# The output bias written into the output banks by ScalarE, and late groups' products in used-up places

## The chip, the cores and the metric

One Trainium2 chip; the kernel runs on 1 core. The metric is the device time of one execution in microseconds (us), lower is better. TensorE (PE, with its weight loads as PEld), VectorE (DVE), ScalarE (ACT), GpSimd (POOL) and the DMA queue of SyncE (SPq) each work through a fixed list of instructions and meet at semaphores.

## The reference

For `x` of 16 x 512 tokens with 128 features (8192 tokens):

```python
xn = (x - mean) / sqrt(var + 1e-5)                  # per token
q, k, v = xn @ w_q + b_q, xn @ w_k + b_k, xn @ w_v + b_v
# 16 heads of 8; each token attends to 7 neighbours (-3..+3) of its sequence
p = softmax(q . k_window / sqrt(8))                 # out of the sequence: -inf
attn = (sum_k p_k v_k) @ w_o + b_o                  # b_o is the output bias
g, e = top2(xn @ Wg.T + bg); g = softmax(g)         # 2 of 8 experts, rank 64
ffn = sum_i g_i * 2 * gelu(xn @ W1[e_i].T) @ W2[e_i].T
out = x + attn + ffn
```

All is float32. A product that needs full precision is made of three products of high and low parts (`f32r` operands).

## The kernel before

**Tiling.** Each of the 128 partitions holds 64 consecutive tokens. They are worked on in 8 groups `t` = 0..7 of 8 tokens a partition, and a group in two halves `h` = 0, 1 of 4 tokens. The stretch of the program that finishes group `t` is called body `t` (`body(t)` on each engine; group 0's is written out). The order of the work is written out by hand for each engine, and every wait is an explicit semaphore.

**Buffers.** `KV` in SBUF is one long array of places of 128 values: query rows of token slots from place 0, value rows from place `V0` = 24 + slot, key rows from `K0` = 51 + slot, so the values and keys of later groups overwrite what is not needed any more, and in late groups the first places are used up. `prod[h]` holds 7 x 512 values a partition: first the products of a half's queries with its 7 windows of keys, later the probabilities times the 7 windows of values. The PSUM banks are `front[0..1]`, `qbank[0..1]` (queries, then scores), `chain[0..1]` (small transposes, attention sums) and `ybank[0..1]` (the output of half 0 and 1: bias, then experts, then attention).

**What each engine does in body `t`, in its order.**

- TensorE: `attention_out(t-1, 1)` (sums the 7 weighted windows by transposes into `chain[1]`, L1240; for groups 2 to 5 it takes windows 2 to 6 first, L1260, then one window in which GpSimd has added window 1 to 0, L1264), `project_out(t-1, 0)` (times `w_out` into `ybank[0]`, L1271), `scores_T(t)` (L1178), `project_out(t-1, 1)`, `scores(t)` (L1188), `gates_T(t+1)` (L1236), `project(t+2)` (8 positions of three products of 392 columns, through three banks in turn; position j waits until ScalarE has emptied position j-3, L1130), `experts_out(t, 0)` and `(t, 1)` (L1196 bias, L1199 experts), `hidden(t+1)` chunks 0 to 5 (L1223), `attention_out(t, 0)`, `hidden(t+1)` chunks 6, 7, `transposes(t+3)` (L1115).
- ScalarE: `transposed_in(t+2)` (L580), `gate_exp(t+1)` (L661), `attention_in(t-1, 1)` (L655), `output_in(t-1, 0)` (L677), `scores_in(t)` (L666), `output_in(t-1, 1)`, `gates_in(t+1)` (L632), `group_in(t+2)` positions 0 to 4 (L610, L612, L616), `exponentials(t, 0)` (L649), position 5, `exponentials(t, 1)`, positions 6, 7, `normalise(t+3)` (L563), then `hidden` (L626, gelu), `q_in(t+1, 0)` and `(t+1, 1)` (L643) and `attention_in(t, 0)` among the chunks.
- VectorE: `products(t, 0)` (L909), `low_part(t+2)` (L856), `products(t, 1)`, `scores(t)` (L917, L922), `scores_left(t)` (L931), `softmax(t)`, `weighted(t, 0)` (L975), `choose(t+2)`, `weighted(t, 1)`.
- GpSimd: `gated(t, 0)` (hidden values times gates, 4 chunks, L485; ahead of the last one `pair(t-1, 1)`, L473, for groups 2 to 5), `weigh(t+1)` (L451, L466: the gates of the next group, after `gate_exp`), `gated(t, 1)`, `result(t-1, 0)` and `(t-1, 1)` (adds the output to `X`, L442), `products_ahead(t+1)` (L499), `scale_group(t+4)`, `pair(t, 0)`.
- SyncE's queue: `store(t-1)` after `result(t-1, 1)` (L368), then the gates of group `t+1` to DRAM (L354), and, when they are there, back in four spread transfers (L363), for which `gated(t+1, 0)` waits.

VectorE's wait for the place of its products is

```python
if past(t, 1):
    dve.wait_ge(s_oT, 2 * t + h - 1)     # attention_out(t-1, h) has read prod[h]
```

At the end, `last_weighted(0)` and `(1)` give five parts; TensorE runs 30 transposes whose result nobody reads (`TAIL_WARM`, L1365) between `experts_out(7, 1)` and the first part's sum, and the sums, projections (L1359) and `last_result` (L1001) follow.

**The output bias.** `b_o` comes by DMA into two rows; GpSimd splits it into a high and a low row of `bias_r` (L526 to L529; the other rows are zero), VectorE fills `bias_r` with zeros and `ones_r` with ones (L763, L765), and `experts_out` starts each output bank with the product of `ones_r` and `bias_r`, one matmul of 512 columns in `f32r`.

Of the kernel before, what the change touches and what calls it, by code (L numbers as in the profile page):

```python
# [6 lines left out]
BATCH, SEQ, DIM = 16, 512, 128  # L7
# [6 lines left out]
P = 128  # L14
# [43 lines left out]
EARLY = 5  # L58
TURN_FIRST = 2
# [36 lines left out]
def attention_and_experts(nc, x, w_proj, b_proj, w1, wo, bo, w2, const, out):  # L96
# [6 lines left out]
    with ExitStack() as ctx:  # L103
# [20 lines left out]
        bias_r = sb("bias_r", [P, HD], f32r)  # L124
        ones_r = sb("ones_r", [P, P], f32r)
# [42 lines left out]

        early_at = [0, 0]
# [16 lines left out]
        bias_raw = early(0, 64, HD)  # L186
        bias_hi = early(1, 64, HD).bitcast(f32r)
# [50 lines left out]
        s_bias_hi = sem("s_bias_hi")  # L238
        s_bias_r = sem("s_bias_r")
# [81 lines left out]
        def _(sp):  # L321
# [12 lines left out]
            for row in (0, 32):  # L334
                sp.dma_start(bias_raw[row:row + 1, :], bass.AP(bo.tensor, 0, [[0, 1], [0, HALF], [1, DIM]]))\
                    .then_inc(s_bias, 16)
# [47 lines left out]
        def _(pool):  # L384
# [118 lines left out]
            def body(t):  # L503
# [13 lines left out]
                if PAIR_FROM <= t < PAIR_TO:  # L517
# [5 lines left out]
            pool.wait_ge(s_pow, 3)  # L523
            pool.wait_ge(s_bias, 16 * 2)
            pool.wait_ge(s_zero, 3)
            nc.gpsimd.tensor_copy(bias_r[0:1, :], bias_raw[0:1, :]).then_inc(s_bias_r, 1)  # L526
            nc.gpsimd.tensor_copy(bias_hi[32:33, :], bias_raw[32:33, :]).then_inc(s_bias_hi, 1)
            pool.wait_ge(s_bias_hi, 1)
            nc.gpsimd.tensor_tensor(bias_r[32:33, :], bias_raw[32:33, :], bias_hi[32:33, :].bitcast(f32),  # L529
                                    ALU.subtract).then_inc(s_bias_r, 1)  # L530
            pool.wait_ge(s_bias_r, 2)
# [15 lines left out]
        def _(act):  # L547
# [130 lines left out]

            def body(t, odd):
# [8 lines left out]
                scores_in(t)  # L688
                output_in(t - 1, 1)
                if active(t + 1):  # L690
                    gates_in(t + 1)
                if active(t + 2):
                    group_in(t + 2, range(0, 5))
                elif t + 2 == GROUPS:
                    halo_end_in()
# [43 lines left out]
            group_in(2, range(0, 5))  # L739
            exponentials(0, 0)  # L740
# [21 lines left out]
        def _(dve):  # L762
            nc.vector.memset(bias_r[:].bitcast(f32), 0.0).then_inc(s_zero, 1)  # L763
            nc.vector.memset(gates[:], 0.0).then_inc(s_zero, 1)
            nc.vector.memset(ones_r[:].bitcast(f32), 1.0).then_inc(s_zero, 1)  # L765
# [125 lines left out]
            def products(t, h):  # L891
# [12 lines left out]
                if past(t, 1):  # L904
                    dve.wait_ge(s_oT, 2 * t + h - 1)
# [4 lines left out]
                    prod[h][:, k:WINDOW, :], spread(qbank[h][:, 0:1], [0, WINDOW - k], [1, HD]),  # L910
# [505 lines left out]
```

## Time and profile before

| what | value |
|---|---|
| median of 3 runs | 268.66 us (268.64 to 269.27) |
| profiled execution, its own time | 269.89 us |
| its span in the profile | 268.1 us |
| TensorE matmuls / weight loads busy | 252.6 us (94%) / 232.4 us (87%) |
| VectorE busy | 243.7 us (91%) |
| ScalarE busy | 167.8 us (63%) |
| GpSimd busy | 187.1 us (70%) |
| chain that ended last, by engine | PE 71%, DVE 17%, ACT 9%, DMA 1% |
| granted TensorE clock | 1.00 of full speed in every stretch looked at |

The span runs from the first to the last instruction; the profiled execution's own time is 1.8 us longer. Matmuls overlap, so that the time one costs in a stream is the distance from its start to the next one's, not its duration. An engine that is nearly always busy may still not set the end: what does is read from the chain of waits and from who waits for whom.

### The profile page before, as it was taken

How to read it: one execution, taken by the hardware profiler on the slowest of the kernel's cores; microseconds unless marked ns; L12 is line 12 of the kernel's file. 1: busy time of each engine (PE TensorE's matmuls, PEld its weight loads, DVE VectorE, ACT ScalarE, POOL GpSimd, SP SyncE). 2: the span in 40 equal slices, each digit the busy share in tenths (PEclk: the TensorE clock that was granted, in tenths of full speed). 3: DMA queues.
4: the chain of work that ended last, by engine and by line, in shares of the span. 5: the costliest groups of instructions: out<-in, count | busy, mean ns of one | idle time of the engine just before them, and what ended most of it. 6: DMA issues, size and time to landing. Idle time of an engine off the chain costs nothing.

```text
span 268.1 us, 5144 instructions
## 1 busy us (share of the span) xinstructions
PE 252.6 (94%) x1824; PEld 232.4 (87%) x1824; DVE 243.7 (91%) x517; ACT 167.8 (63%) x444; POOL 187.1 (70%) x196
## 2 busy tenths in 40 slices
PE   3989987898999999999999999999999999999995
PEld 3577777787999889998999889988999999799984
DVE  4969998999999979999899989997999989979993
ACT  1299997585679575877578686967464654544111
POOL 2632309992699969997999799929995699549400
PEclk9999999999999999999999999999999999999999
DMA  6655385001931490169005920285025800590202
GB/s 228 211 158 158 96 200 104 2 0 43 211 68 76 133 189 4 49 152 196 1 4 128 213 57 0 92 204 107 1 84 146 169 2 17 157 212 13 81 0 78
DMA packets 13400, 27.12 MB, mean 101 GB/s; under 512 B 1080, under 2 KB 2751, under 8 KB 13375
## 3 DMA queue, kind: packets, MB, share of 16 engines
q1 hardware_dynamic: 12940, 26.15, 39.4%
q10 hardware_dynamic: 434, 0.65, 0.8%
q8 instruction: 14, 0.23, 0.4%
q14 instruction: 12, 0.09, 0.1%
HBM read 22.34 MB, written 4.46 MB: 100 GB/s over the span
## 4 chain that ended last, share of the span: by engine, by line
PE 71%; DVE 17%; ACT 9%; DMA 1%; issue 1%; ACTq 0%; DVEq 0%
PE ybank L1199 15%; PE front L1223 10%; PE chain L1240 8%; PE front L1130 7%; PE chain L1260 7%; PE chain L1178 5%; DVE qbank L917 4%; PE ybank L1271 3%; PE chain L1223 3%; DVE prod L975 3%; PE chain L1130 3%; DVE prod L909 2%; PE front L1115 2%; ACT hid L626 2%; DVE qbank L960 1%; DMA const_sb<-in_const_dram 1%
## 5 line engine op out<-in xcount | busy, mean ns | idle before, releaser
L485 POOL TENSOR_TENSOR hid<-hid,spread_gates 128x512 f32<-128x512 f32 x64 | 80.2, 1287 | 20.3 <-DMA spread_gates<-gates_dram 16.8
L975 DVE TENSOR_TENSOR prod<-qbank,KV 128x3584 f32<-128x3584 f32 (+2 forms) x19 | 62.1, 3292 | 0.0
L1199 PEld LDWEIGHTS ybank<-w_sb,hid 128*128 128x128 f32 x512 | 59.7, 192 | 0.7
L1199 PE MATMUL ybank<-w_sb,hid 128*128 128x128 f32 x512 | 59.7, 275 | 0.0
L909 DVE TENSOR_TENSOR prod<-qbank,KV 128x2560 f32<-128x2560 f32 (+1 forms) x16 | 47.3, 2955 | 8.9 <-PE chain L1264 5.7
L626 ACT ACTIVATE hid<-front 128x512 f32<-128x512 f32 x48 | 27.5, 594 | 13.4 <-PE front L1223 11.2
L499 POOL TENSOR_TENSOR KV<-KV 128x1024 f32<-128x1024 f32 x14 | 33.0, 2381 | 0.0
L917 DVE TENSOR_REDUCE qbank<-prod 128x320 f32<-128x2560 f32 (+1 forms) x8 | 23.7, 2960 | 0.2
L432 POOL TENSOR_TENSOR group_rstd<-group_rstd,const_sb 128x8 f32<-128x8 f32 (+1 forms) x6 | 8.6, 1431 | 21.3 <-DVE group_rstd L796 21.3
L1240 PE MATMUL chain<-const_sb,prod 128*128 128x128 f32 x189 | 22.1, 273 | 1.1 <-ACT gT L632 0.7
L1240 PEld LDWEIGHTS chain<-const_sb,prod 128*128 128x128 f32 x189 | 20.8, 141 | 2.4 <-ACT gT L632 1.1
L1223 PE MATMUL front<-x_hi,w_lo 128*128 128x512 f32 x48 | 20.7, 431 | 1.6 <-ACT logit L616 1.0
L1130 PE MATMUL front<-wp_lo,x_hi 128*128 128x392 f32 x48 | 17.1, 356 | 2.7 <-DVE x_lo L856 1.7
L610 ACT ACTIVATE KV<-front 128x256 f32<-128x256 f32 x48 | 18.7, 389 | 1.4 <-PE front L1130 1.4
L655 ACT ACTIVATE oT_sb<-chain 128x512 f32<-128x512 f32 x14 | 8.4, 599 | 17.7 <-PE chain L1240 9.6
L563 ACT ACTIVATE xn<-X,group_shift,group_rstd 128x127 f32<-128x127 f32 x48 | 19.1, 512 | 0.0
L1223 PE MATMUL front<-x_lo,w_hi 128*128 128x512 f32 x48 | 19.1, 398 | 0.0
L1223 PE MATMUL front<-x_hi,w_hi 128*128 128x512 f32 x48 | 18.9, 395 | 0.0
L1260 PE MATMUL chain<-const_sb,prod 128*128 128x128 f32 x160 | 18.8, 273 | 0.0
L1260 PEld LDWEIGHTS chain<-const_sb,prod 128*128 128x128 f32 x160 | 17.9, 141 | 0.7
L649 ACT ACTIVATE qbank<-qbank 128x448 f32<-128x448 f32 x16 | 8.4, 528 | 15.3 <-DVE qbank L960 14.9
L442 POOL TENSOR_TENSOR X<-X,oT_sb 128x512 f32<-128x512 f32 x14 | 17.6, 1283 | 0.0
(163 smaller groups left out, 596.5 us busy)
## 6 DMA issues: line engine op xcount, KB each, us to landing
spread_gates<-gates_dram SPq DMA_DIRECT2D x32, 512.0 KB, 8.2
X<-in_x_dram SPq DMA_DIRECT2D x7, 512.0 KB, 3.5
out_dram<-X SPq DMA_DIRECT2D x7, 512.0 KB, 2.8
X<-in_x_dram SPq DMA_DIRECT2D x2, 256.0 KB, 4.0
out_dram<-X SPq DMA_DIRECT2D x2, 256.0 KB, 2.0
prod<-in_x_dram SPq DMA_DIRECT2D x2, 168.0 KB, 4.8
prod<-in_w_dram ACTq DMA_DIRECT2D x1, 256.0 KB, 5.1
w_sb<-in_w_dram SPq DMA_DIRECT2D x1, 256.0 KB, 4.0
```

Source lines behind the costliest of these rows:

```text
L485: nc.gpsimd.tensor_tensor(hid[:, i, :], hid[:, i, :], spread_gates[:, m, h * HD:(h + 1) * HD], ALU.mult).then_inc(s_hidg, 1)
L499: nc.gpsimd.tensor_tensor(ahead(n, h), spread(KV[:, slot, 0:1], [0, AHEAD], [1, HD]), spread(windows(K0, slot), [DIM, AHEAD], [1, HD]), AL ...
L563: last = act.activation(xn[:, j, 0:FREE], X[:, bass.ds(n * GROUP + j, 1), 0:FREE], ACT.Identity, bias=shift[:, j:j + 1], scale=rstd[:, j:j ...
L626: act.activation(hid[:, i, :], rounds[i % 3][:], ACT.Gelu).then_inc(s_hid, 1)
L909: nc.vector.tensor_tensor(prod[h][:, k:WINDOW, :], spread(qbank[h][:, 0:1], [0, WINDOW - k], [1, HD]), spread(windows(K0, slot + k), [DIM, ...
L917: last = nc.vector.tensor_reduce(qbank[1][:, n:HALF * WH], spread(prod[1][:, by_pool(t), 0:1], [HEAD_DIM, HALF * WH - n], [1, HEAD_DIM]), ...
L975: return nc.vector.tensor_tensor(spread(prod[h][:, 0, first * DIM:first * DIM + 1], [HD, WINDOW], [HEAD_DIM, pairs], [1, HEAD_DIM]), sprea ...
L1130: last = nc.tensor.matmul(bank[:, 0:width], a, b[:, 0:width], start=i == 0, stop=i == 2)
L1199: last = nc.tensor.matmul(ybank[h][:, j * DIM:(j + 1) * DIM], hid[:, h * CHUNKS + m, j * P:(j + 1) * P], w2_sb[:, m, :], start=False, stop ...
L1223: last = nc.tensor.matmul(rounds[i % 3][:], a[:, m * P:(m + 1) * P], c[:, h * HALF:(h + 1) * HALF, :], start=a is w1_lo, stop=a is w1_hi a ...
L1240: last = nc.tensor.matmul(bank[:, j * P:(j + 1) * P], prod[h][:, k, j * DIM:(j + 1) * DIM], ident, is_transpose=True, start=k == 0, stop=k ...
L1260: nc.tensor.matmul(chain[h][:, j * P:(j + 1) * P], prod[h][:, k, j * DIM:(j + 1) * DIM], ident, is_transpose=True, start=j == 0 and k == 2 ...
```

## The change

The bias comes by one DMA to all 128 partitions (`bias_sb`); before TensorE's expert products ScalarE copies it four times side by side into the output bank, and the expert products are added to it. The matmul with `ones_r`, the preparation of `bias_r` on GpSimd and VectorE, and TensorE's wait for `output_in` go; TensorE waits for the copy instead. The copy of half 0 stands between `scores_in(t)` and `output_in(t-1, 1)` in ScalarE's list, that of half 1 between `gates_in(t+1)` and `group_in(t+2)`, and it waits until ScalarE's own copy of the bank has ended.

The second half's products of groups 5, 6 and 7, and the first half's of group 7, go to places 16 to 35 and 36 to 55 of `KV` instead of `prod[h]`. They wait for the scores of the group before (VectorE's own), not for `attention_out(t-1, h)`; that wait moves to `weighted`. The transposes that write `front` or `ybank` are written as matmuls of which only the first has its start flag set.

```diff
+FAR_FROM = 5
...
-        bias_r = sb("bias_r", [P, HD], f32r)
-        ones_r = sb("ones_r", [P, P], f32r)
+        bias_sb = sb("bias_sb", [P, DIM])
...
+        far = [KV[:, first:first + (WINDOW - AHEAD) * HALF, :].rearrange("p (k j) n -> p k (j n)", j=HALF)
+               for first in (2 * AHEAD * HALF + (WINDOW - AHEAD) * HALF, 2 * AHEAD * HALF)]
+
+        def near(t, h):
+
+            if t == GROUPS - 1 or (t >= FAR_FROM and h == 1):
+                return far[h]
+            return prod[h][:, by_pool(t):WINDOW, :]
...
-            for row in (0, 32):
-                sp.dma_start(bias_raw[row:row + 1, :], bass.AP(bo.tensor, 0, [[0, 1], [0, HALF], [1, DIM]]))\
-                    .then_inc(s_bias, 16)
+            sp.dma_start(bias_sb[:], bass.AP(bo.tensor, 0, [[0, P], [1, DIM]])).then_inc(s_bias, 16)
...
-            nc.gpsimd.tensor_copy(bias_r[0:1, :], bias_raw[0:1, :]).then_inc(s_bias_r, 1)
-            nc.gpsimd.tensor_copy(bias_hi[32:33, :], bias_raw[32:33, :]).then_inc(s_bias_hi, 1)
-            pool.wait_ge(s_bias_hi, 1)
-            nc.gpsimd.tensor_tensor(bias_r[32:33, :], bias_raw[32:33, :], bias_hi[32:33, :].bitcast(f32),
-                                    ALU.subtract).then_inc(s_bias_r, 1)
...
+            def bias_in(t, h):
+
+                if not past(t, 1) and h == 0:
+                    act.wait_ge(s_bias, 16)
+                    act.wait_ge(s_xlo, 6)
+                elif past(t, 1):
+                    act.wait_ge(s_y_sb, 2 * t + h - 1)
+                act.activation(ybank[h][:].rearrange("p (j n) -> p j n", j=HALF),
+                               spread(bias_sb[:, 0:1], [0, HALF], [1, DIM]), ACT.Copy).then_inc(s_ybias, 1)
+
             def body(t, odd):
...
                 scores_in(t)
+                bias_in(t, 0)
                 output_in(t - 1, 1)
                 if active(t + 1):
                     gates_in(t + 1)
+                bias_in(t, 1)
                 if active(t + 2):
                     group_in(t + 2, range(0, 5))
...
             group_in(2, range(0, 5))
+            for h in range(2):
+                bias_in(0, h)
             exponentials(0, 0)
...
-            nc.vector.memset(bias_r[:].bitcast(f32), 0.0).then_inc(s_zero, 1)
             nc.vector.memset(gates[:], 0.0).then_inc(s_zero, 1)
-            nc.vector.memset(ones_r[:].bitcast(f32), 1.0).then_inc(s_zero, 1)
...
-                if past(t, 1):
+                if near(t, h) is far[h]:
+                    dve.wait_ge(s_score[1], t)
+                elif past(t, 1):
                     dve.wait_ge(s_oT, 2 * t + h - 1)
...
                 nc.vector.tensor_tensor(
-                    prod[h][:, k:WINDOW, :], spread(qbank[h][:, 0:1], [0, WINDOW - k], [1, HD]),
+                    near(t, h), spread(qbank[h][:, 0:1], [0, WINDOW - k], [1, HD]),
...
             def weighted(t, h):
 
                 dve.wait_ge(s_prob, 2 * t + h + 1)
+                if near(t, h) is far[h]:
+                    dve.wait_ge(s_oT, 2 * t + h - 1)
                 weighted_part(t, h, 0, HALF).then_inc(s_pv, 1)
...
                     for j in range(HALF):
-                        last = nc.tensor.transpose(turned(n)[h][:, j * P:(j + 1) * P],
-                                                   xn[:, h * HALF + j, :], ident)
+                        last = nc.tensor.matmul(turned(n)[h][:, j * P:(j + 1) * P], xn[:, h * HALF + j, :], ident,
+                                                is_transpose=True, start=j == 0, stop=True, skip_group_check=True)
...
                 pe.wait_ge(s_hidg, 2 * CHUNKS * t + (h + 1) * CHUNKS)
-                if past(t, 1):
-                    pe.wait_ge(s_y_sb, 2 * t + h - 1)
-                nc.tensor.matmul(ybank[h][:], ones_r[:], bias_r[:], start=True, stop=False, skip_group_check=True)
+                pe.wait_ge(s_ybias, 2 * t + h + 1)
```

`scores`, `scores_left` and `scores_T` read their products through `near(t, h)` too.

## Rows read from the trace of the kernel before

**Rows 1.** The page: busy time of each engine, share of the span, instructions.

```profile
PE 252.6 (94%) x1824; PEld 232.4 (87%) x1824; DVE 243.7 (91%) x517; ACT 167.8 (63%) x444; POOL 187.1 (70%) x196
```

**Rows 2.** The chain that ended last, in time: start us, us, what.

```profile
55.80 3.57 PE ybank L1199 x32
...
168.37 3.57 PE ybank L1199 x32
...
172.18 3.57 PE ybank L1199 x32
...
258.35 1.75 PE chain L1240 x14
```

**Rows 3.** Windows of two bodies: length, busy time of each engine, clock, DMA.

```profile
158.94:188.04 29.10, 28.95 (x216) 27.14 (x216) 26.88 (x46) 20.83 (x55) 22.77 (x22) 1.00 0.38 93
...
215.77:240.67 24.90, 24.67 (x193) 22.98 (x192) 23.28 (x17) 11.73 (x21) 17.58 (x17) 1.00 0.42 100
```

**Rows 4.** Timeline, body 4: ScalarE and weight loads: start us, us, engine, line [idle].

```profile
162.53 0.49 ACT L666 ACTIVATE scT<-chain 128x384 f32<-128x384 f32 x1 [2.07 <-PE chain L1178]
...
163.43 0.60 ACT L677 ACTIVATE oT_sb<-ybank 128x512 f32<-128x512 f32 x1 [0.40 <-PE ybank L1271]
...
163.92 0.26 ACT L632 ACTIVATE gT<-chain 64x128 f32<-64x128 f32 x1
...
164.40 0.38 ACT L610 ACTIVATE KV<-front 128x256 f32<-128x256 f32 x1 [0.22 <-PE front L1130]
...
164.84 0.19 ACT L616 ACTIVATE logit<-front 128x8 f32<-128x8 f32 x1
...
165.11 0.19 PEld L1130 LDWEIGHTS front<-wp_lo,x_hi 128*128 128x128 f32 x1
...
167.74 0.53 ACT L649 ACTIVATE qbank<-qbank 128x448 f32<-128x448 f32 x1 [0.55 <-DVE qbank L960]
```

**Rows 5.** All instructions of L643: ns min/median/max, first and last start.

```profile
L643 ACT ACTIVATE qbank<-KV x16: 590/598/603, 23.6 to 238.1; 128x512 f32<-128x512 f32 x16
```

**Rows 6.** Timeline of VectorE: second products of bodies 6 and 7.

```profile
215.77 2.82 DVE L909 TENSOR_TENSOR prod<-qbank,KV 128x2560 f32<-128x2560 f32 x1 [1.21 <-PE chain L1264]
...
240.67 2.83 DVE L909 TENSOR_TENSOR prod<-qbank,KV 128x2560 f32<-128x2560 f32 x1 [1.42 <-PE chain L1240]
```

**Rows 7.** Timeline, bodies 3, 4, 6: GpSimd's pair sums, TensorE's loads that need them.

```profile
127.68 1.28 POOL L473 TENSOR_TENSOR prod<-prod 128x512 f32<-128x512 f32 x1
...
129.12 0.47 PEld L1264 LDWEIGHTS chain<-const_sb,prod 128*128 128x128 f32 x4
...
156.41 1.28 POOL L473 TENSOR_TENSOR prod<-prod 128x512 f32<-128x512 f32 x1
...
158.23 0.47 PEld L1264 LDWEIGHTS chain<-const_sb,prod 128*128 128x128 f32 x4
...
213.57 1.27 POOL L473 TENSOR_TENSOR prod<-prod 128x512 f32<-128x512 f32 x1
...
215.03 0.47 PEld L1264 LDWEIGHTS chain<-const_sb,prod 128*128 128x128 f32 x4
```

**Rows 8.** Timeline of GpSimd: gate weights, results, last gating.

```profile
187.74 0.20 POOL L451 TENSOR_TENSOR g_first<-g_exp,const_sb 128x8 f32<-128x8 f32 x1 [0.56 <-ACT g_exp L661]
...
224.25 2.51 POOL L442 TENSOR_TENSOR X<-X,oT_sb 128x512 f32<-128x512 f32 x2
...
238.39 9.93 POOL L485 TENSOR_TENSOR hid<-hid,spread_gates 128x512 f32<-128x512 f32 x8 [6.93 <-DMA spread_gates<-gates_dram]
```

**Rows 9.** Timeline of TensorE at the end.

```profile
249.24 3.73 PE L1199 MATMUL ybank<-w_sb,hid 128*128 128x128 f32 x32
...
256.42 1.75 PE L1240 MATMUL front<-const_sb,prod 128*128 128x128 f32 x14 [0.18 <-DVE prod L975]
```

**Rows 10.** Timeline at the start: GpSimd and ScalarE, where they wait.

```profile
17.55 1.64 POOL L432 TENSOR_TENSOR group_rstd<-group_rstd,const_sb 128x8 f32<-128x8 f32 x1 [3.22 <-DVE group_rstd L796]
...
49.87 0.53 ACT L649 ACTIVATE qbank<-qbank 128x448 f32<-128x448 f32 x1 [3.30 <-DVE qbank L960]
```

More of the change, by code:

```diff
@@ L185, in attention_and_experts @@
         last_one = early(0, 1, P)
-        bias_raw = early(0, 64, HD)
-        bias_hi = early(1, 64, HD).bitcast(f32r)
         halo_xn = early(1, P, HALO, DIM)
@@ L237, in attention_and_experts @@
         s_w1_lo = sem("s_w1_lo")
-        s_bias_hi = sem("s_bias_hi")
-        s_bias_r = sem("s_bias_r")
+        s_ybias = sem("s_ybias")
         s_stat0 = sem("s_stat0")
@@ L522, in _ @@
             inverse_root(2, halo_rows, 0, HALO)
-            pool.wait_ge(s_pow, 3)
-            pool.wait_ge(s_bias, 16 * 2)
-            pool.wait_ge(s_zero, 3)
-            nc.gpsimd.tensor_copy(bias_r[0:1, :], bias_raw[0:1, :]).then_inc(s_bias_r, 1)
-            nc.gpsimd.tensor_copy(bias_hi[32:33, :], bias_raw[32:33, :]).then_inc(s_bias_hi, 1)
-            pool.wait_ge(s_bias_hi, 1)
-            nc.gpsimd.tensor_tensor(bias_r[32:33, :], bias_raw[32:33, :], bias_hi[32:33, :].bitcast(f32),
-                                    ALU.subtract).then_inc(s_bias_r, 1)
-            pool.wait_ge(s_bias_r, 2)
             inverse_root(3, group_rows, 0, GROUP)
@@ L917, in scores @@
                 last = nc.vector.tensor_reduce(qbank[1][:, n:HALF * WH],
-                                               spread(prod[1][:, by_pool(t), 0:1],
+                                               spread(near(t, 1)[:, 0, 0:1],
                                                       [HEAD_DIM, HALF * WH - n], [1, HEAD_DIM]), AX, ALU.add)
@@ L931, in scores_left @@
                 nc.vector.tensor_reduce(qbank[0][:, n:HALF * WH],
-                                        spread(prod[0][:, n * HEAD_DIM // HD, n * HEAD_DIM % HD:],
+                                        spread(near(t, 0)[:, n * HEAD_DIM // HD - by_pool(t), n * HEAD_DIM % HD:],
                                                [HEAD_DIM, HALF * WH - n], [1, HEAD_DIM]),
@@ L992, in last_weighted @@
                 dve.wait_ge(s_prob, 2 * t + h + 1)
+                dve.wait_ge(s_oT, 2 * t + h - 1)
                 for a, b in LAST_PARTS[h]:
@@ L1073, in _ @@
             choose(0)
-            dve.wait_ge(s_bias_r, 2)
             products(0, 0)
@@ L1173, in scores_T @@
                         pe.wait_ge(s_qk, 2 * t + 1)
-                    src = ahead(t, 0) if c < early else prod[0]
-                    first = src[:, c * P // HW:c * P // HW + 1, 0:1]
+                    src, k = (ahead(t, 0), c * P // HW) if c < early else (near(t, 0), c * P // HW - by_pool(t))
+                    first = src[:, k:k + 1, 0:1]
                     for d in range(HEAD_DIM):
@@ L1331, in _ @@
             pe.wait_ge(s_w2_scaled, 1)
-            pe.wait_ge(s_bias_r, 2)
             project(2, 0)
```

## The prediction, made before the changed kernel was timed

> **What bounds the kernel now.** I read four views in this order. The page says that TensorE is busy for 94% of the span and VectorE for 91% [rows 1]: two engines near full, so a saving on one counts only until the other, or a loop through a third, is reached. The chain that ended last shows which rules where: from 55.8 us TensorE's products follow each other without a gap to body 6; then VectorE leads, and TensorE again from 258.35 [rows 2]. The windows show the margins: in body 4 TensorE works 28.95 of 29.10 us and VectorE 26.88; in body 6 TensorE works 24.67 of 24.90, so it has only 0.23 to spare where VectorE leads [rows 3]. The timelines show the waits: VectorE's second products wait 1.21 and 1.42 us for TensorE's `attention_out` [rows 6]; and GpSimd does not wait for TensorE but for the spread gates' DMA, 6.93 us in body 7 [rows 8]. The last is what the reader should look at longest. GpSimd gates, adds results, SyncE stores and sends the next gates, they land, GpSimd gates again. From the results at 224.25 to the landing at 238.39 it is 14.1 us, with nothing of TensorE in it. That loop goes round at its own pace, 28.73 us from one `pair` to the same one a body later (127.68 to 156.41), just under TensorE's 29.10 [rows 3, 7].
>
> **1. TensorE without the bias products.** Between the end of one half's expert products, 168.37 + 3.57 = 171.94, and the next half's start at 172.18 lies the bias: 0.24 us [rows 2]. Two a body: 0.48. Of group 0's two, the one ahead of 55.80 lies on the chain (0.24); the first lies before `hidden(1)`, which needs evictions that stand behind an exponential that waits for VectorE [rows 10]; it gives nothing.
>
> The Trainium skill gives less: "TensorE: Matmul & The Clock Gate", section Back-to-back issue gap, has some 131 ns between sustained products of 512 columns. By that a body would save 0.26 instead of 0.48 and the whole sum below would come to 2.1 instead of 2.2 us, because the GpSimd loop takes up most of either. The trace's 0.24 is used.
>
> **2. ScalarE's copies.** No row shows a copy of repeated values, but `q_in` copies 128x512 from SBUF to PSUM in 598 ns [rows 5], and two such instructions start 0.49 apart (163.43 to 163.92) [rows 4]. Copy 0 fits in the 0.40 us of idle ahead of `output_in`: it starts where L666 lets go, about 0.37 after 162.53 (384 columns at 0.49 for 512), and lets go at about 163.4. Copy 1 must await the end of `output_in`, 164.03, and starts at about 164.08; `group_in` then starts at about 164.57 instead of 164.40: 0.17 late. TensorE's position 3 waits for position 0 to be emptied; now that is at 164.84 + 0.19 = 165.03, and its weights load at 165.11 [rows 4]. With some 0.05 for the semaphore (see 3) there is 0.03 to 0.08 of slack. So of 0.17 about 0.1 becomes a stall of TensorE. Bounds: 0 (a late weight load is absorbed) and 0.65 (both copies take 0.6 unoverlapped, less the idle 0.40 and 0.22, and each ends with a semaphore). I take 0.1, as the row it is nearest to is a plain copy. Net gain of a body: 0.48 - 0.1 = 0.38. Queued behind the copies are `output_in`, `gates_in`, K/V/Q evictions and the exponentials; the exponential waits 0.55 for VectorE, more than 0.17 [rows 4]. Copies in group 0 lie in 3.30 us of idle [rows 10].
>
> **3. Where GpSimd stops the gain.** `attention_out(t-1, 1)` ends with products that need `pair`. In body 3 pair ends at 127.68 + 1.28 = 128.96 and the weights load at 129.12 [rows 7]: at most 0.16 of slack, so I put a semaphore at 0.05 (bounds 0 and 0.16). GpSimd's loop itself starts 0.24 earlier, by group 0's saving. TensorE alone would be 0.24 + 4 x 0.24 - 2 x 0.1 = 1.0 early here; it can be 129.12 - (128.96 - 0.24 + 0.05) = 0.35. Body 4: 0.35 + 0.38 = 0.73, and pair allows 158.23 - (157.69 - 0.24 + 0.05) = 0.73. Body 5: 1.1, in which GpSimd's wait of 0.56 for `gate_exp` [rows 8] goes, since ScalarE is 1.1 early: the loop is now 0.24 + 0.56 = 0.80 early. Body 6: 1.48 wanted, pair allows 215.03 - (214.84 - 0.80 + 0.05) = 0.94 [rows 7].
>
> **4. Far places.** VectorE's waits of 1.21 and 1.42 for `attention_out` go [rows 6]. The like one of body 5 goes too, but `products(6, 0)`, still near, meets TensorE again. VectorE starts body 6 with TensorE's 1.48 (`attention_out(5, 0)` comes before the stopping pair) and is 1.48 + 1.21 = 2.7 early, then 2.7 or more. The products are of the same size and cost the same. In body 6 TensorE had 0.23 to spare, so it becomes the one that is late.
>
> **5. The end.** The last gating ends at 238.39 + 9.93 = 248.32 [rows 8]; 0.80 earlier is 247.52. `experts_out(7, 1)` may start at about 247.6 instead of 249.24: 1.64. TensorE reaches that point at about 247.45 (0.94 and two bias products in body 6, 0.23 of lost idle, two bias products in body 7, less 0.1 for copy 0). Then 3.6 of products, the fixed 30 transposes, and the first part's sum, which had waited 0.18 for VectorE [rows 9] and no longer does: 1.82. That sum's 14 products take 14 x 3.57 / 32 = 1.56 in a stream [rows 2], so it ends at 256.42 + 1.56 = 257.98, and the second waited until 258.35 [rows 2]: 0.37 more. VectorE's 2.7 covers 2.2.
>
> **6. At nothing.** GpSimd's three bias operations lie ahead of a wait of 3.22 us [rows 10]; if that cover were gone, three operations would cost at most 3 x 1.28 by `pair` [rows 7]. VectorE's two memsets precede its wait for `x`. SyncE issues one DMA instead of two, but of 128 rows, 64 KB, behind the halo's. I allow 0 to 0.3 us for it and take 0. The rewritten transposes are the same instructions.
>
> **Sum.** 0.24 + 0.56 (loop) + 0.84 (slack between the last gating and the experts) + 0.18 + 0.37 = 2.2 us. The profiled execution would take 269.89 - 2.2 = 267.7, with a span of 265.9; the median lies 1.23 below that execution: **266.5 us**. Its own range, with landings 0.3 earlier or 0.5 later and stalls between their bounds, is 265.8 to 267.2.
>
> **Rivals.**
> - *TensorE sets the whole time* (chance 0.13): the loop moves up with it, if landings come sooner once the store does. The gain is then all of TensorE's: 0.24 + 5 x 0.38 + 4 x 0.24 + 0.23 + 0.18 + 0.37 = 3.9, 264.8 us. For it: TensorE is 94% busy. Against: the loop's 28.73 has no TensorE in it.
> - *The loop gives nothing* (0.20): the 0.56 stays because ScalarE reaches `gate_exp` no earlier, or the last landing comes half a microsecond later. The gain is 0.3 to 1.6, centre 1.1: 267.6 us. For it: intervals between pairs vary by several tenths, and one landing sets the end. Half of this is below 0.3%.
> - *Slower* (0.06): the copy makes ScalarE load a table, 1.28 us (as before `exponentials` or gelu), ahead of `group_in`. TensorE's stall is then about 1.4 a body, the five bodies with a projection lose 0.9 each, 4.6 in all, against 0.24 + 4 x 0.24 + 0.23 + 0.18 + 0.37 = 2.0 won elsewhere: 271.3 us. It decides from a stall of about (5 x 0.48 + 2.0 + 0.8) / 5 = 1.0. Against: `output_in`, the same function in the same place, shows no load. The Trainium skill agrees ("ScalarE: Activation LUTs", section Table sets: copy is in every set), and so does the trace.
>
> **How the numbers follow.** The forecast has 0.61, the rivals 0.13, 0.20 and 0.06. A difference under 0.3%, 0.8 us, can hardly be told from none. Faster: 0.61 + 0.13 + half of 0.20 and a little = 0.84; within 0.3% 0.10; slower 0.06. The range leaves out the slow case and the low edge of the small gains, and takes in the rival of 264.8: 264.7 to 267.7.
>
> **What would show it.** (1) No L1196; `experts_out` halves 3.57 apart. (2) The new ACT copy at about 0.6 us; L610's first start 0.1 to 0.2 later against TensorE's `gates_T`. (3) L1264 waiting for POOL L473 in bodies 3 and 6, about 0.6 each. (4) L451 of body 5 without a wait; POOL's last gating at about 237.6. (5) No wait of L909 for PE in bodies 5 to 7, second products. (6) `experts_out(7, 1)` starting right behind the last L485, TensorE without a gap from there to the end. Wrong would be: ScalarE's copy over 0.8 us, landings that shift by more than 0.5 us, or L1264 with no wait for GpSimd.

## The result, and the profile after

The changed kernel takes 267.73 us (median of 20 runs, 266.12 to 270.12), the kernel before on the same chip and in the same session 269.62 us (median of 20, 268.64 to 270.46). The ratio is 0.9937, with a 95% interval of 0.9921 to 0.9953: 1.7 us faster, between 1.3 and 2.1. Here and below a ratio leaves out any run that is more than 1.5% above the fastest of its own kernel: one of these 20 (270.12), one each in experiments 3 and 4 (402.5 and 1433.3), and two in experiment 5. The forecast of 266.5 us is 1.23 us too low, and the measured time lies 0.03 us above the range's upper end. The profiled execution took 267.87 us with a span of 266.1, against 269.89 and 268.1 before: 2.0 us less, where 2.2 was forecast.

Part of these 2.0 us is probably not the change's. The two executions differ in their first 15 us, in products that the change does not touch (TensorE's timeline, first before, then after):

```profile
11.11 1.92 PE L1312 MATMUL qbank<-prod,const_sb 128*128 128x512 f32 x2
...
14.47 0.42 PE L1130 MATMUL front<-wp_lo,x_hi 128*128 128x392 f32 x1
```

```profile
9.86 1.02 PE L1321 MATMUL qbank<-prod,const_sb 128*128 128x512 f32 x2
...
12.94 0.42 PE L1141 MATMUL front<-wp_lo,x_hi 128*128 128x392 f32 x1
```

The same two products took 1.92 and 1.02 us, and the first projection starts 1.5 us later in the one than in the other. Both kinds of start occur with either kind of kernel: the first projection starts at 12.6 to 13.2 in the profiled executions of experiments 1, 2, 3, 6, 8, 10, 11 and 12, and at 14.2 to 14.9 in those of 4, 5, 7 and 9. The granted clock is given as 1.00 in both; why the products take longer in some executions is not shown. So times after the start in one trace must not be set against those in the other to better than about a microsecond; medians of many runs can be, and so can distances inside one trace.

The page of the changed kernel, busy time and the shares of the chain that ended last. It answers to [rows 1]:

```profile
PE 247.7 (93%) x1808; PEld 227.6 (86%) x1808; DVE 243.8 (92%) x515; ACT 174.4 (66%) x460; POOL 184.4 (69%) x193
...
POOL 34%; DMA 21%; PE 18%; DVE 12%; ACT 8%; issue 5%; SPq 2%; POOLq 0%; DVEq 0%; ACTq 0%
```

TensorE is busy for 4.9 us less, yet the span is only 2 us shorter. The chain says why: GpSimd and the DMA queues hold 55% of it now, TensorE 18%. The piece of it between groups 5 and 6, and then the end (start us, us, what; it answers to [rows 2]):

```profile
195.58 2.47 POOL X L446 x2
198.07 0.34 SPq L372
198.51 2.54 DMA gates_dram<-gT
201.07 0.58 SPq L367
201.70 7.46 DMA spread_gates<-gates_dram
209.32 3.77 POOL hid L489 x3
...
223.84 3.84 PE ybank L1208 x32
...
247.91 3.84 PE ybank L1208 x32
251.75 3.27 PE front L1373 x30
```

This is the whole loop: the results are added, the store is issued, the gates go out to DRAM, come back spread over the partitions, and GpSimd may gate. The reader is to see that no TensorE piece stands in it until 223.84 (the loop holds the chain from 68.6 us on); there `experts_out(6, 1)` starts 0.04 us behind the gating of group 6, and after it the chain is TensorE's to the end.

ScalarE in body 4, in time, answers to [rows 4]:

```profile
161.58 0.49 ACT L661 ACTIVATE scT<-chain 128x384 f32<-128x384 f32 x1 [2.07 <-PE chain L1189]
161.96 0.60 ACT L681 ACTIVATE ybank<-bias_sb 128x512 f32<-128x512 f32 x1
162.48 0.59 ACT L672 ACTIVATE oT_sb<-ybank 128x512 f32<-128x512 f32 x1
...
163.12 0.59 ACT L681 ACTIVATE ybank<-bias_sb 128x512 f32<-128x512 f32 x1
163.64 0.37 ACT L605 ACTIVATE KV<-front 128x256 f32<-128x256 f32 x1
```

The first copy sits in the old idle: `output_in` starts 0.90 after L661, as before. The second does not fit: the first eviction starts 1.16 after `output_in` where it started 0.97 after (164.40 - 163.43): 0.19 late. All sixteen copies:

```profile
L681 ACT ACTIVATE ybank<-bias_sb x16: 585/597/625, 44.9 to 244.5; 128x512 f32<-128x512 f32 x16
```

VectorE's second products of bodies 6 and 7 ([rows 6]), and GpSimd's pair sums with the loads that need them ([rows 7]), from the timelines:

```profile
212.82 2.81 DVE L918 TENSOR_TENSOR KV<-qbank,KV 128x2560 f32<-128x2560 f32 x1
...
237.59 2.82 DVE L918 TENSOR_TENSOR KV<-qbank,KV 128x2560 f32<-128x2560 f32 x1 [0.97 <-ACT qbank L638]
```

```profile
127.00 1.27 POOL L477 TENSOR_TENSOR prod<-prod 128x512 f32<-128x512 f32 x1
...
155.99 1.28 POOL L477 TENSOR_TENSOR prod<-prod 128x512 f32<-128x512 f32 x1
...
213.04 1.28 POOL L477 TENSOR_TENSOR prod<-prod 128x512 f32<-128x512 f32 x1
```

```profile
128.32 0.42 PEld L1273 LDWEIGHTS chain<-const_sb,prod 128*128 128x128 f32 x4 [0.38 <-POOL prod L477]
...
157.32 0.42 PEld L1273 LDWEIGHTS chain<-const_sb,prod 128*128 128x128 f32 x4 [0.31 <-POOL prod L477]
...
214.37 0.42 PEld L1273 LDWEIGHTS chain<-const_sb,prod 128*128 128x128 f32 x4 [0.98 <-POOL prod L477]
```

VectorE starts those products 2.95 and 3.08 us earlier and waits no more for TensorE. TensorE now waits for `pair` in three bodies, 1.7 us together. GpSimd in its timeline ([rows 8]), and TensorE at the end ([rows 9]):

```profile
187.25 0.19 POOL L455 TENSOR_TENSOR g_first<-g_exp,const_sb 128x8 f32<-128x8 f32 x1
...
223.74 2.50 POOL L446 TENSOR_TENSOR X<-X,oT_sb 128x512 f32<-128x512 f32 x2
...
237.94 9.92 POOL L489 TENSOR_TENSOR hid<-hid,spread_gates 128x512 f32<-128x512 f32 x8 [6.99 <-DMA spread_gates<-gates_dram]
```

```profile
251.59 3.44 PE L1373 MATMUL front<-const_sb 128*128 128x128 f32 x30
254.86 1.69 PE L1249 MATMUL front<-const_sb,prod 128*128 128x128 f32 x14
256.39 1.69 PE L1249 MATMUL chain<-const_sb,prod 128*128 128x128 f32 x14
```

The last gating ends at 247.86 and `experts_out(7, 1)` starts at 247.91: what was 0.92 us of slack is 0.05. TensorE came there at nearly the same time by itself: its weight loads had stopped for only 0.20 us. The first sum comes 1.56 earlier than at 256.42, the second 1.96 earlier than at 258.35, neither with a wait. The last gating itself came only 0.45 earlier.

### The profile page after: what moved, and what is told of

Same layout as the page of the kernel before. It is cut to its first block, busy times and chain, and to the rows that moved or that the text cites. A ratio compares the mean times of both kernels' runs of the same rounds, so it can differ in the third digit from the quotient of the medians.

```text
span 266.1 us, 5126 instructions
## 1 busy us (share of the span) xinstructions
PE 247.7 (93%) x1808; PEld 227.6 (86%) x1808; DVE 243.8 (92%) x515; ACT 174.4 (66%) x460; POOL 184.4 (69%) x193
## 4 chain that ended last, share of the span: by engine, by line
POOL 34%; DMA 21%; PE 18%; DVE 12%; ACT 8%; issue 5%; SPq 2%; POOLq 0%; DVEq 0%; ACTq 0%
POOL hid L489 20%; DMA spread_gates<-gates_dram 15%; DMA gates_dram<-gT 5%; POOL X L446 5%; PE ybank L1208 4%; POOL g_first L455 4%; PE chain L1249 3%; DVE prod L984 3%; POOL prod L477 2%; PE front L1232 2%; PE front L1249 1%; DVE qbank L926 1%; DMA X<-in_x_dram 1%; POOL g_sel L455 1%; PE front L1373 1%
## 5 line engine op out<-in xcount | busy, mean ns | idle before, releaser
L489 POOL TENSOR_TENSOR hid<-hid,spread_gates 128x512 f32<-128x512 f32 x64 | 80.2, 1284 | 24.7 <-DMA spread_gates<-gates_dram 24.7
L1208 PEld LDWEIGHTS ybank<-w_sb,hid 128*128 128x128 f32 x512 | 58.4, 192 | 2.4 <-POOL hid L489 2.1
L918 DVE TENSOR_TENSOR prod<-qbank,KV 128x2560 f32<-128x2560 f32 (+1 forms) x12 | 36.0, 2999 | 5.4 <-PE chain L1273 4.1
L1141 PE MATMUL front<-wp_hi,x_lo 128*128 128x392 f32 x48 | 16.4, 342 | 0.0
L1141 PE MATMUL front<-wp_hi,x_hi 128*128 128x392 f32 x48 | 16.4, 342 | 0.0
```

The lines of the kernel that those rows point to most:

```text
L489: nc.gpsimd.tensor_tensor(hid[:, i, :], hid[:, i, :], spread_gates[:, m, h * HD:(h + 1) * HD], ALU.mult).then_inc(s_hidg, 1)
L918: nc.vector.tensor_tensor(near(t, h), spread(qbank[h][:, 0:1], [0, WINDOW - k], [1, HD]), spread(windows(K0, slot + k), [DIM, WINDOW - k], ...
L1141: last = nc.tensor.matmul(bank[:, 0:width], a, b[:, 0:width], start=i == 0, stop=i == 2)
L1208: last = nc.tensor.matmul(ybank[h][:, j * DIM:(j + 1) * DIM], hid[:, h * CHUNKS + m, j * P:(j + 1) * P], w2_sb[:, m, :], start=False, stop ...
```

## Experiments

Three theories had to be told apart. *Loop*: GpSimd's loop through the store takes up the gain. *TensorE*: the price of the removed products is smaller than 0.24 each, or the copies cost more than 0.1 a body, so there never was more to gain. *Scatter*: the difference comes from landings that vary from run to run. Each result is a median and a ratio to the kernel before, run on the same chip in the same session.

**1 and 2. The loop taken away, after and before.** SyncE issues the next gates ahead of the store, so they no longer wait for the result additions.

```diff
 for n in range(GROUPS):
+    spread_out(n)
     if n >= 2:
         store(n - 2)
-    spread_out(n)
```

> The changed kernel with one edit: SyncE sends the next gates out and back before it stores the results, so the return trip of the gates no longer starts behind GpSimd's results. The landing should come some 5 us sooner in each body (issue right after the last gated product instead of 5.4 us later). Theory 'the loop GpSimd - SyncE - gates DMA sets the pace and the end': GpSimd stops waiting for the gates, TensorE's L1273 no longer waits for pair, and the gain over the kernel before rises from 1.7 us to 3.3 to 4.2 us (ratio 0.984 to 0.988); the scatter over runs shrinks below that of the changed kernel. Rival 'TensorE's stalls behind ScalarE's copies eat the gain': the loop does not matter, the ratio stays at 0.992 to 0.995.

> The kernel before with the same edit of SyncE's order alone. Theory of the loop: before the change the loop was just shorter than TensorE's body (28.73 against 29.10), so it gains little: 0 to 0.5 us (ratio 0.998 to 1.000), and what it gains is in body 7, where experts_out(7,1) waited for nothing, so about 0. Rival 'the loop's late landings already cost time in most runs before': 1 us or more (ratio below 0.997).

Measured: after with gates first 264.79 us (264.43 to 265.56), ratio 0.9825 [0.9798, 0.9851]; before with gates first 268.87 us (268.46 to 269.94), ratio 0.9978 [0.9957, 0.9998]. SyncE's issues ahead of group 7, first in the changed kernel and then with the gates first:

```profile
226.26 0.34 SPq L372 DMA_DIRECT2D out_dram<-X  x1
226.71 0.48 SPq L358 DMA_DIRECT2D gates_dram<-gT  x1
229.25 3.24 SPq L367 DMA_DIRECT2D spread_gates<-gates_dram  x4
```

```profile
217.92 0.48 SPq L358 DMA_DIRECT2D gates_dram<-gT  x1
221.10 3.22 SPq L367 DMA_DIRECT2D spread_gates<-gates_dram  x4
224.37 1.42 SPq L372 DMA_DIRECT2D out_dram<-X  x1
```

The gates leave 8.8 us earlier; the results themselves come 2.8 earlier (220.99 for 223.74), so the order alone gives 6.0 where some 5 was expected. The chain of the changed kernel with gates first, and GpSimd's waits for landings ahead of the gating in all eight groups:

```profile
PE 76%; DVE 12%; ACT 7%; issue 2%; DMA 1%; DVEq 0%; ACTq 0%
...
  DMA spread_gates<-gates_dram: 2.3, 2
```

24.7 us of waiting for landings in seven groups have become 2.3 in two, TensorE's L1273 waits for `pair` no more, and TensorE has the chain again. The gain over the kernel before is 1.75%, 4.7 us, more than the 3.3 to 4.2 expected, which its interval (from 4.0) just reaches. The same edit is worth 1.1% to the changed kernel and 0.2%, 0.6 us, to the one before (0 to 0.5 expected): before, loop and TensorE were nearly as long as each other. With the loop gone, the change of this case is worth 1.54% (0.9825 against 0.9978), 4.1 us (3.2 to 5.0), not 1.7. That agrees with the 3.9 of the rival in which TensorE sets the whole time, worked out with 0.24 a product and 0.1 a body for the copies. The TensorE theory, by which there was never more to gain, falls.

**3 and 4. Each half of the change alone, with the loop in place.** In the first, `near()` returns only the near places (two lines out) and the last group's wait for `s_oT` goes; in the second, the far places stay and the bias comes from TensorE's row products as before.

```diff
 def near(t, h):
-    if t == GROUPS - 1 or (t >= FAR_FROM and h == 1):
-        return far[h]
     return prod[h][:, by_pool(t):WINDOW, :]
```

> Only the first half of the change: ScalarE writes the bias, all products stay in prod (VectorE waits for attention_out in bodies 5 to 7 as before). Theory: VectorE's waits for attention_out(5,1) and (6,1) hold; these end about 0.5 and 1.2 us earlier than before, so the end moves by about 1.2 us (ratio 0.994 to 0.997), some 0.6 us less than the whole change. Rival 'the bias copies give nothing by themselves': ratio 0.999 or more.

> Only the second half of the change: far places, bias still by TensorE's product. Theory: VectorE is 2.6 us early at the end, but TensorE has only 0.23 us to spare in body 6 and follows with the gaps of 0.18 and 0.37 us at the end: gain 0.5 to 0.9 us (ratio 0.9965 to 0.998). Rival 'VectorE's waits were the bound': 2 us or more (ratio below 0.993).

Measured: bias alone 268.78 us (from 267.95), ratio 0.9973 [0.9946, 0.9999]; far places alone 268.77 us (from 268.04), ratio 0.9968 [0.9943, 0.9992]. The intervals are as wide as the effects; together the halves give 0.6%, as the whole does. The far half is in the range expected for it; the bias half is just above its 0.994 to 0.997, and its interval takes in the rival's 0.999 too. The last gating of each profiled execution:

```profile
236.74 9.91 POOL L487 TENSOR_TENSOR hid<-hid,spread_gates 128x512 f32<-128x512 f32 x8 [6.92 <-DMA spread_gates<-gates_dram]
```

```profile
240.64 4.99 POOL L495 TENSOR_TENSOR hid<-hid,spread_gates 128x512 f32<-128x512 f32 x4 [7.29 <-DMA spread_gates<-gates_dram]
246.42 3.73 POOL L495 TENSOR_TENSOR hid<-hid,spread_gates 128x512 f32<-128x512 f32 x3 [0.79 <-DMA spread_gates<-gates_dram]
```

Against the whole change's 237.94 the one is 1.2 us early and the other 2.7 late. But most of that stands there from the first body on: GpSimd begins to add the results of group 0 at 80.60 in the one and at 83.95 in the other, against 81.86. From there to the last landing it is 156.1 us in the whole change as in the bias half, and 156.7 in the far half. The landings vary by themselves too. From the end of the results to the gating that they release it took 11.2 to 12.7 us in the profiled executions of the kernels that store first, and the six trips of one execution together took 70.0 to 71.2 in experiments 3 to 6 and 10, and 69.9 in the changed kernel. So in a kernel in which the loop sets the pace one execution can differ from another by a microsecond or two, where the range had 0.3 to 0.5 for one landing.

**5 and 6. The loop made longer.** One more addition on GpSimd, which nothing reads, ahead of the result additions, in the changed kernel and in the one before.

```diff
+nc.gpsimd.tensor_tensor(idle_out[:].rearrange("p (k n) -> p k n", k=2), spread(ident[:, 0:1], [0, 2], [1, P]),
+                        spread(ident[:, 0:1], [0, 2], [1, P]), ALU.add)
 for h in range(2):
     result(t - 1, h)
```

> The changed kernel, with one more addition of 128x256 on GpSimd (about 0.65 us, half of the 1.28 of a 128x512 one) ahead of the two result additions of each body. It is work that nothing reads; it only makes the loop results, store, gates out, gates landing, gating longer, in six rounds (the gates of groups 2 to 7). Loop theory: the changed kernel hangs on that loop in every body, so it loses about 6 x 0.65 = 3.9 us against the changed kernel, which is 1.7 under the kernel before: about +2.2 us on the kernel before (3.0 to 4.5 us lost is taken as agreement). Rival (TensorE sets the end, landings are hidden): under 0.5 us lost, still about 1.5 under the kernel before.

> The kernel before with the same 128x256 addition of about 0.65 us ahead of its two result additions. Its loop was 28.73 us against TensorE's 29.10, with 0.84 us of slack at the end. Loop theory: the longer loop, 29.4, is now above 29.10, so the kernel loses 3.9 less the slack of about 0.8 to 1.7: 2.2 to 3.1 us, less than the changed kernel loses, and the difference between the two kernels shrinks to about 0.3 to 1.0 us. Rival (TensorE sets the end): under 0.5 us lost and the difference stays 1.7.

Measured: after 271.64 us (270.23 to 275.84, all nine runs; 271.04 for the seven that the ratio uses), ratio 1.0070 [1.0039, 1.0101]; before 272.89 us (271.96 to 274.02), ratio 1.0113 [1.0085, 1.0142]. The addition takes 0.62 us:

```profile
L516 POOL TENSOR_TENSOR idle_out<-const_sb x7: 602/619/631, 82.7 to 254.1; 128x256 f32<-128x256 f32 x7
```

The changed kernel loses 1.0070 - 0.9937 = 1.33%, 3.6 us, as six times 0.62 is 3.7, inside the 3.0 to 4.5 expected. The kernel before loses 3.0 us, inside its 2.2 to 3.1. Each loss is known to about 0.9 us, so that all of the 3.7 arrives at the end, and that the kernel before keeps back the 0.84 of slack that the prediction gave it, agrees with the times but is not shown by them. The rival's loss of under 0.5 is ruled out in both. The chain of the kernel before has changed sides (it was 71% TensorE's):

```profile
POOL 34%; DMA 31%; PE 15%; ACT 7%; issue 4%; DVE 4%; SPq 3%; POOLq 1%; ACTq 0%
```

The difference between the two kernels falls from 1.7 to 1.2 us, where 0.3 to 1.0 was expected; with intervals of 0.8 us on each this tells neither from the other.

**7 and 8. The halves with the loop gone.** The edits of 3 and 4, each with the gates first.

> Only the bias half of the change (ScalarE writes the banks), with the gates' DMA issued ahead of the store so that the loop through the store is gone. With TensorE setting the pace up to body 4 and TensorE and VectorE by turns behind it, the bias half should give its whole price: 0.24 + 5 x 0.38 + 3 x 0.48 = 3.6 us less what VectorE's 0.23 of margin and its 2.7 us/body work withhold in bodies 5 to 7. Against the kernel before with the same order (268.9): 265.5 to 266.5. If a stall behind the copies were larger than 0.1 a body it would be above 267. Rival (VectorE rules from body 5): it gains only 0.24 + 5 x 0.38 = 2.1, about 266.8.

> Only the far places for the late groups' products, with the gates' DMA issued ahead of the store. TensorE had 0.23 us to spare in body 6 and starts the first last sum 0.18 us and the second 0.37 late; with VectorE out of the way by 1.2 us a body it should gain 0.23 to 0.8 us on the kernel before with the same order (268.9): 268.1 to 268.7. If VectorE had ruled the last bodies, it would gain 2 to 2.7 us: 266.2 to 266.9.

Measured: bias alone 266.65 us (266.08 to 267.97), ratio 0.9890 [0.9862, 0.9917]; far places alone 267.58 us (267.25 to 268.68), ratio 0.9931 [0.9904, 0.9957]. Against the kernel before with gates first (0.9978) the bias is worth 0.9% or 2.4 us, the far places 0.5% or 1.3 us, both together 4.1; each of the three is known to about 0.9 us. The bias half's time lies just above the 265.5 to 266.5 that I expected and just below the rival's 266.8, so it doesn't decide between them. The far half gives more than the 0.2 to 0.8 expected and less than the 2 of the case in which VectorE ruled the last bodies. The chains, first of the bias half, then of the far half, each with gates first:

```profile
PE 71%; DVE 17%; ACT 9%; DMA 1%; issue 1%; ACTq 0%; DVEq 0%
```

```profile
PE 85%; ACT 8%; DVE 4%; DMA 1%; issue 1%; ACTq 0%
```

These shares include the start, where VectorE's part differs from one execution to another. Behind 100 us, with the gates first, VectorE holds some 35 us of the chain in both kernels with the near places (experiments 2 and 7) and 0.7 us in both with the far ones (experiments 1 and 8): the far places take VectorE off the path. That part of the price of the bias can be had only then would follow, but the sum of the halves, 3.7 us, isn't told from the whole's 4.1 by the times.

**9. The control for 5.** The same addition of 0.62 us in the changed kernel with gates first.

> The changed kernel with the gates' DMA issued ahead of the store, and the same 128x256 addition on GpSimd (0.62 us measured) ahead of the two result additions. Loop theory: the gates no longer wait for the results, so the addition lies on no loop; GpSimd then has slack in every body (it waits 18.5 us in seven times for the exponential of the gates), and the time stays within 0.5 us of the 264.8 without it. Rival (the 3.6 us that the same addition costs the changed kernel come from GpSimd's own work and not from the loop through the store): it costs 3 us or more here too, 268 us.

Measured: 265.17 us (264.28 to 266.51), ratio 0.9804 [0.9763, 0.9845], against 0.9825 without the addition: no cost within 0.5%. GpSimd's waits ahead of the gating:

```profile
  DMA spread_gates<-gates_dram: 3.2, 4
```

The same work costs 3.6 us with the loop through the store and nothing that can be measured without it, and the rival's 268 us is out. That settles that it is the loop, and not GpSimd's busy time, that limits the changed kernel.

**10. The transposes at the end.** `TAIL_WARM` 14 in place of 30, in the changed kernel.

> The changed kernel with 14 instead of 30 transposes of the identity ahead of the last sums. In its trace they take 3.27 us (0.109 each), begin right behind the last expert products and end at 254.86, while VectorE had the first part of the last products ready at 251.27 + 7.87 / 5 = 252.84. If TensorE sets the end from the last gating on, as forecast, 16 x 0.109 = 1.7 us are saved: 1.7 under the changed kernel, 3.4 under the kernel before. If the end is set by VectorE, nothing is saved. If TensorE loses its clock without them, it is slower.

Measured: 267.75 us (266.03 to 268.41), ratio 0.9903 [0.9865, 0.9941], against 0.9937 with 30: 0.9 us less, with an uncertainty as large; not shown by the times. TensorE's timeline at the end:

```profile
248.91 3.84 PE L1208 MATMUL ybank<-w_sb,hid 128*128 128x128 f32 x32 [1.73 <-POOL hid L489]
252.59 1.69 PE L1373 MATMUL front<-const_sb 128*128 128x128 f32 x14
254.12 1.69 PE L1249 MATMUL front<-const_sb,prod 128*128 128x128 f32 x14
```

From the last experts to the first sum it is 5.21 us instead of 254.86 - 247.91 = 6.95: 1.74 saved, as expected. But in this execution the last half of the gates landed so late that the experts waited 1.73 us and began 1.0 later than in the other. The stretch is shorter, as it was to be; in the time of this kernel the scatter of the loop covers it.

**11 and 12. The second copy late, and all together.** ScalarE's second copy goes behind the projection's first five evictions (gates first in both); the last kernel has 14 transposes too.

```diff
 if active(t + 1):
     gates_in(t + 1)
-bias_in(t, 1)
 if active(t + 2):
     group_in(t + 2, range(0, 5))
 elif t + 2 == GROUPS:
     halo_end_in()
+bias_in(t, 1)
```

> The changed kernel with the gates first, and ScalarE's second bias copy moved behind the first five evictions of the projection. In the trace the second copy puts the first eviction 0.1 us late against TensorE's gates_T (TensorE 4.53 instead of 4.43 from its first projection to its experts). My account of 0.1 us of stall in each of five bodies says: 0.4 to 0.5 us under the 264.8 with the copy in its place (264.3). If the stall is absorbed elsewhere: no difference. If the copy at its new place is late for the second half's experts: slower.

> The changed kernel with all three: gates' DMA first, second copy late, 14 transposes. With the loop gone and TensorE setting the end the terms add: 264.8 - 1.7 - 0.4 = 262.7 us against 269.7 of the kernel before. VectorE's five parts of the last products (7.87 us in a row, the first ready 1.7 us ahead of its sum) then nearly meet TensorE's sums, so anything from 262.5 to 263.5 is in agreement.

Measured: late copy 265.35 us (263.75 to 265.61), ratio 0.9805 [0.9768, 0.9842], against 0.9825 in another session with the copy in its place: 0.5 us less, as expected, but known only to 1.2 us, so the times don't tell it from nothing. ScalarE's timeline in body 4 is clearer:

```profile
160.44 0.60 ACT L672 ACTIVATE oT_sb<-ybank 128x512 f32<-128x512 f32 x1
161.40 0.39 ACT L605 ACTIVATE KV<-front 128x256 f32<-128x256 f32 x1 [0.22 <-PE front L1141]
...
164.06 0.63 ACT L681 ACTIVATE ybank<-bias_sb 128x512 f32<-128x512 f32 x1
```

The first eviction starts 0.96 after `output_in` again, waiting 0.22 for TensorE as in [rows 4]. All together: 263.16 us (262.91 to 264.38), ratio 0.9746 [0.9711, 0.9782], inside the 262.5 to 263.5 expected and 2.5% under the kernel before, 1.9% under the changed kernel. Against experiment 11, in the same session, the short tail gives 0.6% (0.1 to 1.1%), 1.6 us where the timeline has 1.74. TensorE at its end:

```profile
247.41 1.69 PE L1373 MATMUL front<-const_sb 128*128 128x128 f32 x14
249.44 1.75 PE L1249 MATMUL front<-const_sb,prod 128*128 128x128 f32 x14 [0.34 <-DVE prod L984]
251.37 1.75 PE L1249 MATMUL chain<-const_sb,prod 128*128 128x128 f32 x14 [0.18 <-DVE prod L984]
```

Here the sums wait for VectorE's last products (0.34 and 0.18 us), so fewer transposes should give nothing more; that wasn't tried.

The two kinds of start are likely to be in these times as well. With the loop gone the runs of most kernels lie in two heaps, in experiment 9 three at 264.3 to 264.5 and three at 265.9 to 266.5. In experiments 7 and 9, whose profiled executions started late, these lie in the upper heap, in 8, 11 and 12, with early starts, in the lower. That agrees with a start worth 1 to 1.6 us at the end; the starts of the other runs were not recorded, so it isn't shown. One pair of traces points the same way: between the kernel before and experiment 2, which differ in SyncE's order alone, the first projections are 1.4 us apart (14.47 and 13.11), the first expert products of body 4 1.2 and the spans 1.2 (268.1 and 266.9).

## Why the prediction was wrong, by its own steps

**The step that failed: from the sum to the time.** The sum gave the profiled execution 267.7 us and a span of 265.9; it took 267.87 and 266.1. The prediction then wrote that "the median lies 1.23 below that execution". That was the median of three runs, 268.66. In the four sessions the kernel before had medians of 269.62 (20 runs), 269.88 (29), 269.52 (14) and 270.36 (12). Its profiled execution, 269.89, lay only 0.27 above the first of these, and the three runs were low ones: 0.96 of the 1.23 us that the forecast missed by comes from there. The other 0.27 is the gain, 1.89 by the medians for 2.16 forecast (1.7 by the ratio). That its profiled execution had the late kind of start, and two of the three runs perhaps the early one, would explain the 1.23; it isn't shown.

That the profiled execution took 267.87 for 267.7 forecast is in part luck. It had a start 1.5 us earlier than the one it is set against, and round trips of the gates that were longer, as the next term shows.

**The term that was mis-sized: the loop's 0.80.** The prediction let GpSimd's last gating move with two things, 0.24 at the start and 0.56 of the exponential's wait in body 5. The wait did go (187.25, no idle). But the gating came at 237.94 instead of 238.39: 0.45 early. The working moved every landing with the issue before it, each trip as long as before, and that is where the term fails. GpSimd began the results of group 0 0.69 earlier (81.86 for 82.55), more than the 0.24, since the start was early. The six trips then took 69.9 us for 69.0 before, each from the end of the results to the gating. The greatest part of this, 0.5, is the trip to group 5 (11.77 for 11.24), so that its gating came 0.13 later than before (181.04 for 180.91), where 0.24 earlier was forecast. (Before, the gating of group 6 waited 3.42 us for ScalarE's hidden values and not for a landing, so there the loop did pass through TensorE's work.) The range allowed 0.3 to 0.5 for a landing; six of them stand in the chain. Why the trips were longer here is open: in experiments 3 to 6 and 10 they took 70.0 to 71.2.

**1, TensorE without the products:** right. There is no row product left, the halves of `experts_out` follow each other without a gap, and in body 4 it is 7.07 us from the first of the expert products to `hidden` (167.13 to 174.20), against 7.53 with the two bias products (167.98 to 175.51): 0.46 for two, or 0.23 each. With the loop away the whole change gives 4.1 us (3.2 to 5.0 by the intervals) where these prices made 3.9. (The busy time is a poorer witness: it falls by 4.9 us here, but by only 2.6 from experiment 2 to experiment 1.) By the 131 ns between sustained 512-column products of the Trainium skill ("TensorE: Matmul & The Clock Gate", section Back-to-back issue gap) the same sum would be 0.13 + 5 x 0.16 + 4 x 0.13 + 0.23 + 0.18 + 0.37 = 2.2 us. The runs don't agree with that: 2.2 lies below the interval, and the traces have 0.23 to 0.24 for a product.

**2, ScalarE's copies:** right in the trace; the times can't tell 0.1 a body from nothing. 597 ns (taken: 598), copy 0 in the idle, `group_in` 0.19 late (forecast 0.17), and that lateness gone when the copy moves. TensorE takes 4.53 us in body 4 from `gates_T`, with which the projection begins (162.60), to its experts (167.13), against 4.43 before (163.55 to 167.98): the 0.1 that was taken. No table load stands between the copies and their neighbours; the Trainium skill has copy in every table set ("ScalarE: Activation LUTs", section Table sets), and the trace agrees.

**3, GpSimd stops the gain:** right in kind. L1273 waits for `pair` in bodies 3 and 6 as forecast, and in 4 as well, and in body 5 it starts right behind it. The weights load 0.80, 0.91 and 0.66 us earlier than before where 0.35, 0.73 and 0.94 were forecast: in body 3 pair itself was 0.68 early instead of 0.24, in body 6 it was 0.53 early instead of 0.80. The start is in these numbers too.

**4, far places:** right in kind. Second products without a wait for TensorE, 2.95 us early for 2.7, in which the early start is again contained. Alone they are worth 1.3 us with the loop gone (0.4 to 2.2), against the 0.23 + 0.18 + 0.37 that the prediction's terms allow them.

**5, the end:** right in order, short in size. `experts_out(7, 1)` 1.33 early (forecast 1.64), the first sum 1.56 (1.82), the second 1.96 (2.19). The shortfall is 0.2 to 0.3 throughout, behind a landing that came 0.35 later than forecast. TensorE's own arrival is given as "about 247.45", but its terms come to 249.24 - 0.94 - 0.48 - 0.23 - 0.48 + 0.1 = 247.2; the forecast doesn't hang on it, since GpSimd's 247.6 is later. In the run TensorE would have been ready at about 247.7, so that an earlier landing alone would have given only 0.2 us more.

**6, at nothing:** the DMA of 64 KB and GpSimd's dropped operations show no cost or gain in the end time that the runs can tell; they weren't tried alone, so taking them at nothing is not shown to be right. GpSimd's first gate weights start 10.3 to 10.8 us behind the first projection in the kernels that prepare `bias_r`, and 10.3 to 10.5 behind it in the others, so a few tenths of the gain may be theirs.

**The rivals.** That TensorE sets all is false for this kernel; once the gates are issued first the gain agrees with it. Of the case in which the loop gives nothing, the 0.56 did go, but the landing came 0.35 late where it says half a microsecond. The measured 1.7 us (1.3 to 2.1) lies between its 0.3 to 1.6 and the forecast's 2.2, and the lower part of the interval doesn't rule it out. The slower one did not occur.

## What to carry to other kernels

When two engines are busy for nine tenths of the time, look for a loop that passes through neither, measure its round from landing to landing, and compare it with the bound's: the difference, here 0.4 us of 29, is about all that work taken off the bound could earn in a body. Then look in the loop for something that needn't be there; two lines of issue order were worth 3.0 us to the changed kernel, nearly twice what the change itself had brought. And take the level of a forecast from many runs; the span of a profiled execution and a median of three are not on one scale to better than a microsecond. Before two traces are set against each other, compare their starts: here they differed by 1.5 us in work that the change doesn't touch.

## What the runs showed of the hardware

A ScalarE copy that repeats 128 values four times (128x512) took 597 ns, the same as one of 512 different values (597; medians of 16). The gates of group 7 can land in two parts: in the profiled executions of experiments 4, 5, 6 and 10 the second column half stopped GpSimd a second time, for 0.71 to 1.30 us, and with the gates first (1, 2, 7, 8, 9, 11 and 12) for 0.30 to 1.04 us; in those of the kernel before, of the changed one and of experiment 3 it did not. The store that is issued behind the gates' reads takes 12.3 us to land instead of 2.8 (medians of seven), and nothing in the program waits for it. After 14 instead of 30 transposes the sums' products took the same 1.69 us for 14, with a granted clock of 0.998 over that execution. The first two products of 512 columns took 1.92 us in some executions and 1.02 in others, with a granted clock of 1.00 given for both.
